# AdaLN attention block on one core: the prologue rebuilt around modulation vectors whose weights are the moving side

## Chip, core and metric

One core of a Trainium2 chip runs the whole block in one launch. The metric is the device time of an execution in microseconds (us). The median of three runs stands for the kernel; the profile shows one further execution.

## What is computed

The reference, cut to what matters here (two batches of 512 rows, width 512; 32 query heads in 8 groups with one key and one value head each, head size 128):

```python
mod = (silu(c) @ wmod).reshape(2, 6, 1, -1)          # c: 2x512, wmod: 512x3072
sa, ca, ga, sb, cb, gb = (mod[:, v] for v in range(6))
ga = sign(ga) * max(|ga|, 0.25); gb = sign(gb) * max(|gb|, 0.25)
h = layernorm(x) * (1 + ca) + sa
x = x + ga * attention(h)     # q, k, v = h @ W + b; rope on q and k; causal softmax; @ Wo + bo
h = layernorm(x) * (1 + cb) + sb
x = x + gb * ffn(h)           # linear layer plus two of eight low-rank experts
```

## The kernel before

All work is float32. A large product is made of three faster fp32r products (`three`, L364 to L366): each operand is split into a high and a low part, and high x high, high x low and low x high are added in PSUM. `project(g, b, k, bank)` makes one item, the 128 x 512 projection of one head in a batch, from four row tiles, so of 12 matmuls. The items of a group are K, V and four Q (`QS`). The small products of the modulation vectors, and the transposes, are plain float32 matmuls.

**Stages.** A prologue makes what the main loop needs for its first step. The loop runs over groups 0 to 6 (`Fori`), and group 7 follows written out, with the end of the block woven into its second batch. A group has eight slots: two batches (b) of four row tiles (i). In a slot TensorE computes the scores of the *next* slot, transposes the probabilities of this one, multiplies them by V and by Wo, and fills the gaps with projections for the batch ahead (`fill`). The engines have their own queues, each in the order of its written program, and wait on semaphores. Nothing is reordered by a scheduler.

**The prologue before** (up to the branch into the loop).
- *SyncE*, the only queue that issues loads here: c, wmod vectors 0 (into `rawo`) and 1 (into the two halves `ropeA` and `ropeB`), x of batch 0, the identity, biases, Wk, Wq, Wv of group 0. Further wmod vectors follow as buffers come free (`s_modp`), then x of batch 1, cos, sin and mask, Wo and eight loads of bo.
- *TensorE*: `vector(v)` (L469) multiplies wmod's 128x128 blocks as stationary weights by siluT as a moving operand of 2 columns: 16 matmuls a vector, accumulated in bank 5, each recorded in the profile as two passes. `turn_x(b)` (L489) transposes the normalised x, 16 matmuls a batch. The order is vectors 0, 1, x of batch 0, vector 2, K, vector 3, Q0, x of batch 1, V, Q1, Q2, Q3, the turn of V, vector 4, then K and Q0 of batch 1, three scores, vector 5, the last score.
- *VectorE*: statistics (L1180, L1186) and normalisation (L1193) of each batch, the split of the modulated h into `hThi` and `hTlo` (L1200, L1202), `rope` (three instructions, L1056 to L1060), and at the end `maximum` (L1074) and `invert` (L1080) for the first four scores, `copy_vectors` with the bounded gates (L1092 to L1101).
- *ScalarE*: six high parts of the weights (`whi`, L683), the modulation (L771), the high parts of rotated q and k (`qk_high`, L688), copies of V, four exponents (L702).
- *GpSimd*: rstd (L920), low parts of the weights (L894), for each item the second half of the rope (`rotate`, L902) and the low part (`qk_low`, L907), then the normalisation of the probabilities (L914).

**What waits for what around the change.** Projections go to banks 6 and 7 (`A_`, `B_`) alternately, so one starts when the rope two items back has left the bank (`s_rope`). A rope writes one of two pairs of buffers in `ropeA` and `ropeB`, and waits until `qk_low` two items back is done. The first fill in the loop, at the end of this chain, waits for the rope of Q0 of batch 1.

## Time and profile before

| | us |
|---|---|
| median of 3 runs | 911.76 (911.64 to 912.34) |
| the profiled execution | 910.55, of which its span 908.4 |
| TensorE busy | 875.2 (96% of the span) |
| VectorE busy | 632.2 (70%) |
| GpSimd busy | 516.7 (57%) |
| ScalarE busy | 407.7 (45%) |

Engine names in the rows are PE (TensorE; PEld is its weight load), DVE (VectorE), ACT (ScalarE), POOL (GpSimd) and SP (SyncE). PEclk is the clock that TensorE was granted as a share of 2.4 GHz. A row of the timeline gives start, duration, engine, line and operation, what is written and read, shapes and how many instructions it merges; in brackets stands how long the engine was idle before and what released it. Matmuls are pipelined, so the ones on record overlap: the step from one start to the next is what one costs in a dense run.

### The profile page before, as it was taken

The page shows a single profiled execution, that of the slowest core. Times are in us where ns is not written, and L with a number is a line of the kernel's source. Part 1 is how long each engine was busy: PE and PEld are TensorE (multiplying, and loading weights), DVE is VectorE, ACT ScalarE, POOL GpSimd, SP SyncE. Part 2 cuts the span into 40 slices and gives each one's busy share as a digit, 9 for nine tenths or more (in the row PEclk, how much of TensorE's full clock was granted, in tenths as well). Part 3 has the DMA queues.
Part 4 walks back from the last instruction along what each step waited for, and adds up shares of the span by engine and source line. Part 5 has one row for each costly group of instructions (what it writes and reads, how often), then busy time and mean ns, then how long its engine had stood idle before and what let it go on. Part 6 is the DMA issues. An engine that isn't in the chain of part 4 may idle for free.

```text
span 908.4 us, 14781 instructions
## 1 busy us (share of the span) xinstructions
PE 875.2 (96%) x4448; PEld 724.1 (80%) x4448; DVE 632.2 (70%) x1485; ACT 407.7 (45%) x1008; POOL 516.7 (57%) x520
## 2 busy tenths in 40 slices
PE   6999999999999999999999999999999999979987
PEld 6887888878787888788878888787878887868776
DVE  3566766777677767776767677776767677787786
ACT  2124444453535444545454444535354445544431
POOL 2245566566656565665665655656565655574563
PEclk9788999999999999999999999999999999988999
DMA  8517002010201010100100020101010101020001
GB/s 301 177 55 163 40 1 71 1 46 0 69 0 46 0 69 0 46 0 13 56 8 39 0 69 0 46 0 69 0 46 0 47 0 46 1 70 24 13 15 56
DMA packets 15351, 38.68 MB, mean 43 GB/s; under 512 B 2528, under 2 KB 3168, under 8 KB 13280
## 3 DMA queue, kind: packets, MB, share of 16 engines
q1 hardware_dynamic: 15328, 38.39, 12.8%
q8 instruction: 12, 0.20, 0.1%
q14 instruction: 11, 0.09, 0.0%
HBM read 36.29 MB, written 2.10 MB: 42 GB/s over the span
## 4 chain that ended last, share of the span: by engine, by line
PE 70%; DVE 12%; ACT 7%; issue 5%; POOL 4%; DMA 1%; SPq 0%; ACTq 0%; DVEq 0%; POOLq 0%
PE bank L364 20%; PE bank L366 19%; PE bank L365 19%; PE bank L409 7%; POOL ropeA L902 3%; ACT prob L702 2%; PE bank L469 2%; ACT pthi L708 2%; DVE ropeB L1060 1%; DVE ropeB L1058 1%; DMA acc<-in_x 1%; DVE bank L1074 1%; POOL qklo L907 1%; DVE wolo L1255 1%; DVE ropeA L1056 1%
## 5 line engine op out<-in xcount | busy, mean ns | idle before, releaser
L914 POOL TENSOR_TENSOR prob<-prob,rinv 128x128 f32<-128x128 f32 (+3 forms) x256 | 188.6, 757 | 166.4 <-DVE rinv L1080 166.0
L364 PE MATMUL bank<-hThi,wqkvhi 128*128 128x512 f32 (+1 forms) x448 | 180.6, 403 | 1.4 <-DVE ropeB L1060 1.1
L366 PE MATMUL bank<-hThi,wqkvlo 128*128 128x512 f32 (+1 forms) x448 | 175.3, 391 | 0.0
L365 PE MATMUL bank<-hTlo,wqkvhi 128*128 128x512 f32 (+1 forms) x448 | 175.2, 391 | 0.0
L702 ACT ACTIVATE prob<-bank,negmax 128x128 f32<-128x128 f32 (+3 forms) x256 | 134.4, 525 | 90.6 <-DVE negmax L1074 90.1
L902 POOL TENSOR_TENSOR ropeA<-ropeA,ropeB 128x512 f32<-128x512 f32 x80 | 103.1, 1289 | 104.0 <-DVE ropeB L1060 103.4
L1085 DVE TENSOR_TENSOR ptlo<-bank,pthi 128x512 fp32r<-128x512 f32 x160 | 109.5, 686 | 65.9 <-ACT pthi L708 65.8
L688 ACT ACTIVATE qkhi<-ropeA 128x512 fp32r<-128x512 f32 x80 | 50.5, 632 | 229.7 <-POOL ropeA L902 229.7
L1074 DVE CUSTOM_DVE_ANT_0 bank<-bank,const 128x128 f32<-128x128 f32 (+3 forms) x256 | 125.3, 496 | 21.9 <-PE bank L366 20.2
L907 POOL TENSOR_TENSOR qklo<-ropeA,qkhi 128x512 fp32r<-128x512 f32 x80 | 103.3, 1292 | 60.2 <-ACT qkhi L688 60.2
L364 PE MATMUL bank<-wohi,ctxhi 128*128 128x512 f32 x256 | 106.9, 418 | 3.4 <-DVE ctxlo L1248 1.2
L366 PEld LDWEIGHTS bank<-hThi,wqkvlo 128*128 128x128 f32 x448 | 86.6, 193 | 17.9
L365 PE MATMUL bank<-wolo,ctxhi 128*128 128x512 f32 x256 | 100.8, 394 | 0.0
L366 PE MATMUL bank<-wohi,ctxlo 128*128 128x512 f32 x256 | 100.5, 393 | 0.0
L364 PEld LDWEIGHTS bank<-hThi,wqkvhi 128*128 128x128 f32 x448 | 87.1, 194 | 16.5 <-DVE ropeB L1060 1.5
L409 PE MATMUL bank<-const,prob 128*128 128x128 f32 x640 | 98.2, 276 | 1.2 <-DVE ptlo L1085 1.2
L365 PEld LDWEIGHTS bank<-hTlo,wqkvhi 128*128 128x128 f32 x448 | 86.9, 194 | 14.2
L708 ACT ACTIVATE pthi<-bank 128x512 fp32r<-128x512 f32 x160 | 94.9, 594 | 5.3 <-PE bank L409 5.3
L364 PE MATMUL bank<-qkhi 128*128 128x128 f32 (+3 forms) x256 | 91.9, 359 | 4.1 <-ACT prob L702 2.5
L409 PEld LDWEIGHTS bank<-const,prob 128*128 128x128 f32 x640 | 74.3, 141 | 14.7 <-DVE vlo L1065 3.7
L366 PE MATMUL bank<-qkhi,qklo 128*128 128x128 f32 (+3 forms) x256 | 83.1, 324 | 0.0
L365 PE MATMUL bank<-qklo,qkhi 128*128 128x128 f32 (+3 forms) x256 | 82.7, 323 | 0.0
(150 smaller groups left out, 1491.0 us busy)
## 6 DMA issues: line engine op xcount, KB each, us to landing
rawq<-in_Wq SPq DMA_DIRECT2D x8, 1024.0 KB, 7.4
rawo<-in_Wo SPq DMA_DIRECT2D x8, 1024.0 KB, 4.8
rawo<-in_wmod SPq DMA_DIRECT2D x3, 1024.0 KB, 6.0
acc<-in_x SPq DMA_DIRECT2D x2, 1024.0 KB, 9.2
rawk<-in_Wk SPq DMA_DIRECT2D x8, 256.0 KB, 2.7
rawv<-in_Wv SPq DMA_DIRECT2D x8, 256.0 KB, 3.0
acc<-in_bo SPq DMA_DIRECT2D x8, 256.0 KB, 8.6
out<-acc SPq DMA_DIRECT2D x8, 256.0 KB, 2.0
```

The costliest lines, as they stand in the source:

```text
L364: nc.tensor.matmul(out, whi, xhi, start=start, stop=False)
L365: nc.tensor.matmul(out, whi, xlo, start=False, stop=False)
L366: return nc.tensor.matmul(out, wlo, xhi, start=False, stop=stop)
L409: last = nc.tensor.transpose(pt_bank[j % 2][:, h * P:(h + 1) * P], prob[i % 2][:, h, j * P:(j + 1) * P], ident)
L688: nc.scalar.activation(qkhi[:, b, r, :], ropeA[:, parity(b, r), :], ACT.Copy).then_inc(s_qkhi, 1)
L702: nc.scalar.activation(prob[i % 2][:, h, 0:(i + 1) * P], s_bank[h][:, 0:(i + 1) * P], ACT.Exp, bias=negmax[:, i % 2, h:h + 1], scale=-1.0, ...
L708: nc.scalar.activation(pthi[:, j, :], pt_bank[j % 2][:, :], ACT.Copy).then_inc(s_pthi, 1)
L902: nc.gpsimd.tensor_tensor(ropeA[:, q, :], ropeA[:, q, :], ropeB[:, q, :], ALU.add).then_inc(s_rot, 1)
L907: nc.gpsimd.tensor_tensor(qklo[:, b, r, :], ropeA[:, parity(b, r), :], qkhi[:, b, r, :].bitcast(F32), ALU.subtract).then_inc(s_qklo, 1)
L914: nc.gpsimd.tensor_tensor(p, p, rinv[:, i % 2, h:h + 1].to_broadcast([P, (i + 1) * P]), ALU.mult).then_inc(s_prob, 1)
L1074: nc.vector.tensor_tensor_reduce(out=s_bank[h][:, 0:w], in0=s_bank[h][:, 0:w], in1=mask[:, S - w:S], scale=-SCALE, scalar=3.0e38, op0=ALU. ...
L1085: nc.vector.tensor_tensor(ptlo[:, j, :], pt_bank[j % 2][:, :], pthi[:, j, :].bitcast(F32), ALU.subtract).then_inc(s_ptlo, 1)
```

## The change

The loop is untouched, but for one call moved into its last group. The prologue changes as follows.

1. *Vectors.* `vector_rows(v)` makes wmod the moving operand: four float32 matmuls of 512 columns, one for each quarter t of the contraction, with siluT (padded with zeros from 2 to 32 columns, `MPAD`) as weights. Quarter t writes partitions 32t to 32t + 31 of a bank. ScalarE copies the bank to `modrow`, and `vector_columns(v)` multiplies it in four 128-column blocks by `pick`, two columns that add the four quarters and turn the row into columns. Vectors alternate between banks 5 and 3.
2. *Loads.* x of batch 0 comes first, in four tiles with a semaphore each. wmod goes to `rawo`, a new buffer `wmx` and `prob[1]`, a load a vector. cos and sin are loaded apart from the mask, and bo in two halves.
3. *Order.* The transposes of x stand between the vectors; K's projection waits for h row tile by row tile. V is projected to bank 4, so three banks serve the projections; the other items of the prologue swap banks.
4. *LayerNorm of batch 1* is applied by ScalarE (scale rstd, bias `shift` = -mean x rstd, which VectorE computes in `centre`). That of batch 0 stays on VectorE and writes in place.
5. *Scores ahead of the last ropes.* VectorE takes the maxima and reciprocals of the first four scores before the ropes of K and Q0 of batch 1, GpSimd normalises before it rotates them, ScalarE takes the exponents before qkhi of K. TensorE computes three scores before Q0 of batch 1 and one after.
6. *Gates.* Each vector is copied to `modT` on its own; `bound_gates` runs in slot (0, 0) of the last group.

The core of the diff:

```diff
+                for t in range(NT):
+                    sp.dma_start(acc[:, t, :], xv[0][:, t, :]).then_inc(s_x[0][t], 16)
                 wm_load(0)
+                sp.dma_start(const[:, 3 * S:], consts[:, 3 * S:]).then_inc(s_ident, 16)
                 wm_load(1)
...
+                def vector_rows(v):
+
+                    pe.wait_ge(s_wm[v], 16)
+                    if v >= 2:
+                        pe.wait_ge(s_mod, v - 1)
+                    for t in range(KT):
+                        last = nc.tensor.matmul(modp[v % 2][t * MPAD:(t + 1) * MPAD, :], siluT[:, t, :], wmt[v][:, t, :],
+                                                start=True, stop=True)
+                    last.then_inc(s_modrow, 1)
+
+                def vector_columns(v):
+
+                    pe.wait_ge(s_rowcopy, v + 1)
                     for f in range(KT):
+                        last = nc.tensor.matmul(modp[v % 2][:, f * B:(f + 1) * B], modrow[:, f * P:(f + 1) * P], pick,
+                                                start=True, stop=True)
                     last.then_inc(s_modp, 1)
...
+                vector_rows(0)
+                pe.wait_ge(s_ident, 16)
+                turn_x(0, (0,))
+                vector_columns(0)
+                vector_rows(1)
+                turn_x(0, (1,))
+                vector_columns(1)
+                turn_x(0, (2, 3))
+                for t in range(KT):
+                    pe.wait_ge(s_hlo, t + 1)
+                    project(0, 0, K_, A_, range(t, t + 1))
                 project(0, 0, QS[0], B_)
+                vector_rows(2)
+                project(0, 0, V_, pt_bank[1])
+                vector_columns(2)
+                turn_x(1, (0, 1, 2))
                 pe.wait_ge(s_rope, 1)
+                project(0, 0, QS[1], A_)
+                vector_rows(3)
+                turn_x(1, (3,))
                 pe.wait_ge(s_rope, 2)
+                project(0, 0, QS[2], B_)
+                vector_columns(3)
+                turn_v(0, 0)
+                vector_rows(4)
                 pe.wait_ge(s_rope, 3)
+                project(0, 0, QS[3], A_)
+                vector_columns(4)
+                vector_rows(5)
                 pe.wait_ge(s_hlo, 2 * KT)
                 pe.wait_ge(s_rope, 4)
+                project(0, 1, K_, B_)
+                vector_columns(5)
                 for h in range(R - 1):
                     scores(0, 0, 0, h, first=True)
-                vector(5)
+                pe.wait_ge(s_rope, 5)
+                project(0, 1, QS[0], A_)
                 scores(0, 0, 0, R - 1, first=True)
...
+                def layer_norm():
+
+                    act.wait_ge(s_shift, 1)
+                    for t in range(NT):
+                        nc.scalar.activation(acc[:, NT + t, :], acc[:, NT + t, :], ACT.Identity,
+                                             bias=shift[:, t:t + 1], scale=rstd[:, NT + t:NT + t + 1])\
+                            .then_inc(s_xn, 1)
...
+                    if last and (b, i) == (0, 0):
+                        bound_gates()
```

TensorE's queue at the start of the prologue. Bank 5 holds the vectors, `rawo` and `ropeA`/`ropeB` wmod, `const` the identity or `pick`; "x15" is fifteen of the same. Before:

```order
L469 MATMUL bank5<-siluT,rawo 128x2 [waits s_wm0,s_silu]
L469 MATMUL bank5<-siluT,rawo 128x2 x15
L469 MATMUL bank5<-siluT,ropeA 128x2 [waits s_wm1]
L469 MATMUL bank5<-siluT,ropeA 128x2
L469 MATMUL bank5<-siluT,ropeB 128x2 x2
```

and after (`acc` is x, normalised in place):

```order
L475 MATMUL bank5<-rawo,siluT 32x512 [waits s_wm0,s_silu,s_pad]
L475 MATMUL bank5<-rawo,siluT 32x512 x3
L495 MATMUL bank0<-const,acc 128x128 [waits s_xn,s_ident]
L495 MATMUL bank0<-const,acc 128x128 x3
L483 MATMUL bank5<-const,modrow 128x2 [waits s_rowcopy]
L483 MATMUL bank5<-const,modrow 128x2 x3
L475 MATMUL bank3<-wmx,siluT 32x512 [waits s_wm1]
L475 MATMUL bank3<-wmx,siluT 32x512 x3
```

Sixteen matmuls of 2 columns a vector have become four of 512 columns and four of 2, and the transposes of x stand between them.

VectorE's queue at the end of the prologue (L1056 to L1060 before, L1103 to L1107 after are a rope; the ISA rows with negmax are a maximum). Before:

```order
L1056 SCALAR_TENSOR_TENSOR ropeA<-bank7,bq_sb,const 128x512 [waits s_proj,s_qklo]
L1058 SCALAR_TENSOR_TENSOR ropeB<-bank7,bq_sb,const 64x512
L1060 SCALAR_TENSOR_TENSOR ropeB<-bank7,bq_sb,const 64x512
L1074 ISA bank0,negmax<-bank0,const 128x128 [waits s_scores]
L1074 ISA negmax 128x1
L1074 ISA bank1,negmax<-bank1,const 128x128 [waits s_scores]
L1074 ISA negmax 128x1
L1080 RECIPROCAL rinv<-rowsum 128x2 [waits s_exp]
```

and after:

```order
L1121 ISA bank0,negmax<-bank0,const 128x128 [waits s_scores]
L1121 ISA negmax 128x1
L1127 RECIPROCAL rinv<-rowsum 128x2 [waits s_exp]
L1103 SCALAR_TENSOR_TENSOR ropeA<-bank7,bk_sb,const 128x512 [waits s_proj,s_qklo]
L1105 SCALAR_TENSOR_TENSOR ropeB<-bank7,bk_sb,const 64x512
L1107 SCALAR_TENSOR_TENSOR ropeB<-bank7,bk_sb,const 64x512
L1103 SCALAR_TENSOR_TENSOR ropeA<-bank6,bq_sb,const 128x512 [waits s_proj,s_qklo]
```

The ropes of K and Q0 of batch 1 have moved from ahead of the four maxima to behind them.

GpSimd's queue at the same place (L902 and L943 rotate, L907 and L948 make low parts, L914 and L955 normalise probabilities). Before:

```order
L902 TENSOR_TENSOR ropeA<-ropeA,ropeB 128x512 [waits s_rope]
L907 TENSOR_TENSOR qklo<-ropeA,qkhi 128x512 [waits s_qkhi]
L902 TENSOR_TENSOR ropeA<-ropeA,ropeB 128x512 [waits s_rope]
L914 TENSOR_TENSOR prob0<-prob0,rinv 128x128 [waits s_rinv]
L914 TENSOR_TENSOR prob0<-prob0,rinv 128x128
```

and after:

```order
L955 TENSOR_TENSOR prob0<-prob0,rinv 128x128 [waits s_rinv]
L955 TENSOR_TENSOR prob0<-prob0,rinv 128x128
L943 TENSOR_TENSOR ropeA<-ropeA,ropeB 128x512 [waits s_rope]
L948 TENSOR_TENSOR qklo<-ropeA,qkhi 128x512 [waits s_qkhi]
L943 TENSOR_TENSOR ropeA<-ropeA,ropeB 128x512 [waits s_rope]
```

The two rotations and the low part of K stand behind the normalisations and directly ahead of the loop.

## Rows read from the trace of the kernel before

**Rows 1.** The page, parts 1 and 2: busy us; 40 slices, tenths.

```profile
PE 875.2 (96%) x4448; PEld 724.1 (80%) x4448; DVE 632.2 (70%) x1485; ACT 407.7 (45%) x1008; POOL 516.7 (57%) x520
...
PEclk9788999999999999999999999999999999988999
```

**Rows 2.** Busy us of each engine in four stretches, then PEclk, DMA share, GB/s.

```profile
8.00:15.00 7.00, 7.00 (x34) 7.00 (x34) 1.86 (x4) 0.63 (x1) 0.00 (x0) 1.00 1.06 372
...
30.60:34.40 3.80, 3.80 (x12) 2.98 (x12) 2.60 (x10) 0.00 (x0) 1.02 (x1) 0.55 0.84 295
...
45.00:50.00 5.00, 5.00 (x31) 4.35 (x29) 4.87 (x7) 2.93 (x5) 1.75 (x2) 1.00 0.00 0
...
64.00:69.00 5.00, 5.00 (x15) 3.90 (x14) 0.91 (x2) 0.66 (x2) 1.28 (x1) 0.56 0.84 299
```

**Rows 3.** DMA issues between 3 and 4 us: KB, us to landing.

```profile
acc<-in_x SPq DMA_DIRECT2D x1, 1024.0 KB, 10.0
```

**Rows 4.** Timeline: the way of x of batch 0, and batch 1's normalisation.

```profile
13.13 2.47 DVE L1180 BATCH_NORM_STATS2 stats<-acc 128x6 f32<-128x512 f32 x4 [9.72 <-DMA acc<-in_x]
...
16.38 1.03 POOL L920 TENSOR_TENSOR rstd<-var,half 128x4 f32<-128x4 f32 x1 [15.53 <-DVE var L1188]
...
17.44 5.71 DVE L1193 TENSOR_SCALAR prob<-acc,mv,rstd 128x512 f32<-128x512 f32 x4 [1.22 <-POOL rstd L920]
...
33.84 1.92 DVE L1193 TENSOR_SCALAR acc<-acc,mv,rstd 128x512 f32<-128x512 f32 x4 [1.13 <-POOL rstd L920]
```

**Rows 5.** Timeline: vector 0 and vector 2 on TensorE.

```profile
7.86 6.96 PE L469 MATMUL bank<-siluT,rawo 128*128 128x2 f32 x32 [7.86 <-DMA rawo<-in_wmod]
...
26.74 3.98 PE L469 MATMUL bank<-siluT,rawo 128*128 128x2 f32 x32
```

**Rows 6.** Steps of matmuls: two of the chain (start, us), and L528's timeline.

```profile
31.10 0.43 PE bank L365
...
34.70 0.23 PE bank L365
...
775.63 1.05 PE L528 MATMUL bank<-const,vt 128*128 128x128 f32 x8
```

**Rows 7.** Timeline: modulation and split; waits up to 80 us (total, times, longest).

```profile
24.52 1.54 ACT L771 ACTIVATE prob<-bank,modT 128x512 f32<-128x512 f32 x2 [4.90 <-PE bank L489]
...
26.44 0.42 DVE L1200 CAST hThi<-prob 128x512 fp32r<-128x512 f32 x1
...
27.51 0.42 DVE L1200 CAST hThi<-prob 128x512 fp32r<-128x512 f32 x1
...
ACT qkhi L688 <- POOL ropeA L902: 34.4, 5, 15.4
```

**Rows 8.** Timeline: a rope and its rotation, last score's maximum, entry into the loop.

```profile
68.78 0.75 DVE L1056 SCALAR_TENSOR_TENSOR ropeA<-bank,bk_sb,const 128x512 f32<-128x512 f32 x1 [3.40 <-PE bank L366]
...
71.14 1.28 POOL L902 TENSOR_TENSOR ropeA<-ropeA,ropeB 128x512 f32<-128x512 f32 x1 [5.61 <-DVE ropeB L1060]
...
72.45 0.63 ACT L688 ACTIVATE qkhi<-ropeA 128x512 fp32r<-128x512 f32 x1 [7.79 <-POOL ropeA L902]
...
73.16 1.27 POOL L907 TENSOR_TENSOR qklo<-ropeA,qkhi 128x512 fp32r<-128x512 f32 x1 [0.74 <-ACT qkhi L688]
...
77.28 0.30 DVE L1074 CUSTOM_DVE_ANT_0 bank<-bank,const 128x128 f32<-128x128 f32 x1 [1.79 <-PE bank L366]
...
78.67 0.58 PE L364 MATMUL bank<-qkhi 128*128 128x256 f32 x1 [1.53 <-DVE modT L1092]
...
81.60 0.62 PE L364 MATMUL bank<-hThi,wqkvhi 128*128 128x512 f32 x1
```

**Rows 9.** Timeline: GpSimd in the loop's first slot, TensorE's next transposes.

```profile
79.13 1.27 POOL L907 TENSOR_TENSOR qklo<-ropeA,qkhi 128x512 fp32r<-128x512 f32 x1
...
87.34 2.04 POOL L914 TENSOR_TENSOR prob<-prob,rinv 128x256 f32<-128x256 f32 x2 [0.47 <-DVE rinv L1080]
...
90.73 0.60 PE L409 MATMUL bank<-const,prob 128*128 128x128 f32 x4
```

241 lines of the change are left out of this document (123 added, 118 removed).

## The prediction, made before the changed kernel was run

> **What bounds the kernel now.** I read the page first: TensorE is busy 96% of the span, and its digits are 9 nearly everywhere but in the first slices, where PEclk is low too [rows 1]. In the loop the engine is full, so the loop ends as early as it starts, and a change of the prologue is worth what it moves TensorE's start into the loop. Second, the stretches [rows 2]: the prologue runs to about 81.6 us, and in 30.6 to 34.4 us and 64 to 69 us the granted clock is 0.55, against 1.00 in 45 to 50 us. Half clock (1.2 GHz) follows each time on a run of 128x2 matmuls. Third, the timeline: the point that I compare is the first projection matmul inside the loop, at 81.60 us [rows 8], because from there TensorE hardly waits.
>
> Up to 30.6 us the prologue waits for data. x comes third behind two 1 MB pieces of wmod: it takes 10.0 us from issue to landing [rows 3]; statistics, rstd and four normalisations bring its end to 17.44 + 5.71 = 23.15 us [rows 4]. From 30.6 us TensorE is busy but for some 3 us, much of that at half clock.
>
> **The change, part by part.**
>
> *x ahead of wmod.* The first 1 MB was there at 7.86 us, when the first matmul on it started [rows 5], the third, x, at 13.13 [rows 4]: 2.64 us per MB, so the second at 10.5. With x first I put its last tile at 7.9 us, wmod's first vector at 10.5 and its second at 13.1. Statistics run per tile at 2.47/4 = 0.62 us, so they end at 8.5; the way to rstd takes 0.78 (16.38 less 13.13 + 2.47), rstd 1.06 up to the next engine's start, and four normalisations 4 x 0.48 = 1.9 (the second set's 1.92 [rows 4]; the first set's 5.71 ran against GpSimd, which is idle here). x is ready at 12.3 us, 11 us sooner. It isn't the end of the wait: TensorE still has vectors 0 and 1 first.
>
> *The vectors.* Before, one vector is 32 recorded matmuls of 2 columns: 6.96 us at the half pace, 3.98 at the full one [rows 5], 0.215 and 0.124 us each. (The clock row shows 1.00 in 8 to 15 us [rows 2], but the pace is that of half clock.) After, it is 8 recorded matmuls that move 512 columns into 32 partitions, and 8 of 2 columns. The second part is 8 x 0.124 = 1.0 us, or 1.7 at half clock. The first part no row shows. Bounds for a full-precision pass of 512 columns: below, the fp32r pass's step of 0.23 us [rows 6]; above, four times the step of a full-precision matmul with 128 columns, L528 [rows 6], (1.05 - 0.275)/7 = 0.111, so 0.444 us (0.275 is a matmul's own length there). All eight in series: 1.8 to 3.55 us. The four matmuls write four different quarters of the partitions, so they may also run side by side: two passes at 0.444, 0.9 us. I take 2.2 us, which is both near the lower bound in series and what a staggered overlap gives (a matmul's second pass beside the next one's first: 5 x 0.444). At half clock 4.4. A vector then costs 3.2 us against 3.98 at full clock: TensorE's own work hardly shrinks (6 x 0.8 = 5 us); the rest must come from clock and waits.
>
> A full set of 128x128 weights before and after each group could cost a pause: a matmul is 0.275 long where its step is 0.111, so 0.16 us; 12 times gives 1.9 us. I take nothing and keep it in the range. The Trainium skill (TensorEngine Tiling, Key Properties) says that a change of tiling mode drains the engine; by it the sum would be 1.9 us longer. No row here shows it.
>
> *Up to the K projection.* From 10.5: vector 0's rows 4.4 us (half clock) to 14.9; four transposes 0.9; its columns 1.7, to 17.5 (ScalarE's row copy hides behind the transposes); vector 1's rows 2.2 to 4.4; transposes 0.9; columns 1.7, at 22.3 to 24.5; then the copy into modT, a modulation of 0.77 and a split into high and low of 1.07 (26.44 to 27.51 us) [rows 7]: the K projection starts at 24.3 to 26.5, say 25.5, against 30.6 before. Twelve matmuls at half clock, 0.43 each [rows 6], end at 30.6.
>
> *From there at full clock*, in the order of the queue: Q0 2.7 (12 x 0.227), vector 2's rows 2.2, V 2.7, columns 1.0, twelve transposes 1.4, Q1 2.7, rows 2.2, four transposes 0.5, Q2 2.7, columns 1.0, turning V 0.5, rows 2.2, Q3 2.7, columns 1.0, rows 2.2, K of the second batch 2.7, columns 1.0, three scores 1.0: 32.4 us, so 63.0. Then Q0 of the second batch 2.7 and the last score 0.3: 66.0, and with small waits 66.5.
>
> *The new last link.* Before, the two last ropes stand ahead of the maxima on VectorE, under vector 5's matmuls. After, the last score is followed by its maximum, exponent and reciprocal (1.4 us: 77.28 to 78.67 before [rows 8]) and then by both ropes, 2 x 2.28 us (three pieces of about 0.76 from 68.78, the rotation that waits for them starting at 71.14), and the loop's first projection waits for the second rope to free its bank: 66.5 + 1.4 + 4.6 = 72.5 us. That is 9.1 us before 81.60. TensorE idles for most of those 6 us.
>
> *What the loop gives back.* Rotation, ScalarE's high part and the low part of the last Q0 follow the rope on GpSimd, as at 71.14, 72.45 and 73.16 before [rows 8], 3.3 us in all, with a K low part in between, so its low part ends some 4.5 us behind the first projection, where it ended at 79.13 + 1.27 = 80.4, 1.2 us ahead of it, before [rows 9]. GpSimd then owes the normalisations and one part of Wo; TensorE's next transposes came at 90.73 [rows 9], 9.1 us behind, with GpSimd about done at 87.34 + 2.04. The slack of this slot takes most of the 5.7 us; I charge 1.5. The idle before it lets the clock fall: some 3 us of work at half clock costs 1.5, of which half lies in the same slack: 0.7. Together 2.2.
>
> *At no cost:* the second LayerNorm on ScalarE (4 x 0.6 us; ScalarE stood idle up to 15.4 us before a qkhi [rows 7]; if the cover went, 2.4 us), the row copies (6 x 0.6, under projections except the first two, counted), the memset, the split of the constants, bo's loads in two halves. The transposes wait for ScalarE where VectorE did; the queue behind it there is qkhi of K, whose reader comes far later. Bounding the gates, five instructions on 16 columns, moves into the last group, with ScalarE waiting for it once; TensorE's fills cover it, and without them it costs up to 1 us, as much as four steps of 0.23.
>
> *Sum:* 910.55 (the profiled execution, 2.1 of it outside its span of 908.4) - 9.1 + 2.2 = 903.7; the median lies 1.2 above that execution, so 904.9.
>
> **The rivals.**
> A, the forecast: 905, from 901.5 to 908 (clock rising 2 us sooner or later, pauses 0 to 1.9, give-back 1 to 4).
> B, the four matmuls run wholly side by side: 0.9 instead of 2.2. Five vectors on the path save 1.3 to 2.6 each, 8 us: 897 (894 to 901). For it: different partitions, different weights. Against: each is two passes of one group, recorded in series for every other matmul of the trace. The Trainium skill (TensorE: Matmul & The Clock Gate, Part 3) reports three column tiles of 32 at 2.38 times the speed; by it an estimate of the rows part is 3.55/2.38 = 1.5 us, between A and B. No row here has such a tile.
> C, no overlap and the upper price: 3.55. Each of six vectors costs 1.35 more, the first two at half clock double: 8 to 9 us dearer before slack. About 1.5 come back because the clock then rises early: 911.5 (909 to 912.5).
> D, slower: the clock. Matmuls into 32 partitions and of 2 columns leave the clock at half as the 128x2 runs do now (0.55 in 30.6 to 34.4 [rows 2], after 3.98 us of them). Each us of the 32.4 us of work after 30.6 that runs at half clock takes one more. If a third does, A becomes 905 + 10.8 = 916. It decides from 7 us on, since that is A's gain; I put it at 916, up to 921 for half.
> E, the scores ahead of the ropes don't do what they say: the ropes land in TensorE's way and GpSimd's backlog costs 4 to 5 us rather than 2.2: 908.
>
> **How the numbers follow.** Chances: A 0.45, B 0.18, C 0.18, D 0.11, E 0.08. The time is A's, 905. The range 897 to 912 leaves out half of B's lower end (0.06) and D with a little of C (0.13). A difference of 0.2% (1.8 us) is about what a measurement of this kernel can tell. Faster by more: A, B, E and a third of C, 0.77; within: the rest of C, 0.12; slower: D, 0.11. The sign is surer than the size, which hangs on one price that no row shows.
>
> **What would show it.** In the profile after: the x statistics end near 8.5 us; vector 0's rows start near 10.5 (A: 4.4 us long; B: 2; C: 7). The K projection starts near 25.5. Later rows parts take 2.2 us at full clock. The granted clock stays 1.00 from about 31 us to 66. VectorE's last rope ends near 72.4, with TensorE idle ahead of the loop's first projection. In the first loop slots, waits of TensorE for GpSimd's prob or wolo of 1 to 2 us. Wrong would be: a rows part outside 1.5 to 3 us, half clock between 35 and 60 us, or a loop start whose lead is lost by 100 us.

## The result, and the profile after

The changed kernel takes 897.98 us (median of 4 runs, 896.66 to 902.7), the kernel before 911.74 beside it (911.64 to 912.34). The ratio is 0.986, with a 95% interval of 0.9837 to 0.9884. The gain is 13.8 us, twice the 6.8 of the forecast. The profiled execution took 896.66 us, of which its span is 894.8.

The page of the changed kernel, its busy times and clock slices, answers to [rows 1]:

```profile
PE 853.8 (95%) x4352; PEld 694.8 (78%) x4352; DVE 624.9 (70%) x1484; ACT 413.5 (46%) x1018; POOL 516.6 (58%) x521
...
PEclk9989999999999999999999999999999999979999
```

TensorE is busy 21.4 us less, and 96 recorded matmuls are gone. As before it is full outside the prologue; the saving is in the first 80 us.

The timeline of TensorE in the changed kernel up to 36 us (start, duration, engine, line, instructions merged, idle before and who ended it) answers to [rows 5]:

```profile
10.41 1.93 PE L475 MATMUL bank<-rawo,siluT 128*32 128x512 f32 x8 [10.41 <-DMA rawo<-in_wmod]
12.27 1.12 PE L495 MATMUL bank<-const,acc 128*128 128x128 f32 x4
13.18 1.29 PE L483 MATMUL bank<-const,modrow 128*128 128x2 f32 x8
14.40 1.07 PE L475 MATMUL bank<-wmx,siluT 128*32 128x512 f32 x8
...
19.49 0.50 PE L370 MATMUL bank<-hThi,wqkvhi 128*128 128x512 f32 x1 [0.53 <-DVE hTlo L1261]
...
22.73 0.50 PE L370 MATMUL bank<-hThi,wqkvhi 128*128 128x512 f32 x1 [1.22 <-DVE hTlo L1261]
...
24.89 0.50 PE L370 MATMUL bank<-hThi,wqkvhi 128*128 128x512 f32 x1 [1.20 <-DVE hTlo L1261]
...
28.52 1.06 PE L475 MATMUL bank<-prob,siluT 128*32 128x512 f32 x8
29.51 0.50 PE L370 MATMUL bank<-hThi,wqkvhi 128*128 128x512 f32 x1
...
34.29 1.05 PE L483 MATMUL bank<-const,modrow 128*128 128x2 f32 x8 [1.75 <-ACT modrow L783]
```

A vector's rows take 1.93 us at half the clock and 0.99 at full (28.52 to 29.51). The K projection starts at 19.49 us, where it was at 30.6 us. Two kinds of wait stand there that the kernel before did not have: 1.22 and 1.20 us for hTlo in the K projection, and 1.75 us for a row copy.

The entry into the loop: the last score's maximum and the two ropes on VectorE, then TensorE's first projection in the loop, from the timeline of both engines; it answers to [rows 8]:

```profile
58.90 0.30 DVE L1121 CUSTOM_DVE_ANT_0 bank<-bank,const 128x128 f32<-128x128 f32 x1 [2.05 <-PE bank L372]
...
59.86 0.75 DVE L1103 SCALAR_TENSOR_TENSOR ropeA<-bank,bk_sb,const 128x512 f32<-128x512 f32 x1
...
63.71 0.74 DVE L1107 SCALAR_TENSOR_TENSOR ropeB<-bank,bq_sb,const 64x512 f32<-64x512 f32 x1
...
64.59 0.79 PE L370 MATMUL bank<-hThi,wqkvhi 128*128 128x512 f32 x1 [2.02 <-DVE ropeB L1107]
```

The first projection in the loop starts at 64.59 us, against 81.60 [rows 8]: 17.0 us sooner. The spans differ by 13.6 us, so the loop gives 3.4 back. The stretches of the changed kernel (busy time of each engine, then the clock, DMA share and GB/s) show where the clock is missed; they answer to [rows 2]:

```profile
36.40:54.00 17.60, 17.60 (x103) 12.57 (x102) 12.23 (x20) 6.74 (x11) 7.44 (x6) 1.00 0.57 213
58.70:62.50 3.80, 2.33 (x14) 1.85 (x13) 3.02 (x7) 0.46 (x2) 1.04 (x3) 0.89 0.00 0
62.50:64.60 2.10, 0.08 (x2) 0.02 (x1) 2.07 (x4) 0.63 (x1) 1.36 (x2) 0.50 0.00 0
64.60:69.00 4.40, 3.77 (x9) 2.46 (x9) 1.31 (x6) 2.23 (x7) 3.41 (x3) 0.56 0.00 2
69.00:76.00 7.00, 6.69 (x27) 4.43 (x28) 4.57 (x13) 5.10 (x13) 5.96 (x6) 1.00 0.09 12
```

The clock holds through the prologue from 36 us, where before it stood at half after each vector (0.55 and 0.56 [rows 2]). It falls at about 61.7 us, where the steps of the score matmuls double, so ahead of the 2.02 us in which TensorE waits for the second rope (62.6 to 64.6), and half clock lasts 3.7 us into the loop. The kernel before was at half clock at its entry too (0.50 in 76 to 80 us), but only for 0.5 us beyond its first projection.

The same kernel, run and profiled again, gives 897.99 us but a different start. Its timeline on TensorE:

```profile
15.16 1.93 PE L475 MATMUL bank<-wmx,siluT 128*32 128x512 f32 x8
...
21.93 0.80 PE L370 MATMUL bank<-hThi,wqkvhi 128*128 128x512 f32 x1
```

Then the stretch of 14 to 18 us, first in this execution, then in the one above (TensorE, its weight loads, VectorE, ScalarE, GpSimd, the clock, DMA share, GB/s):

```profile
14.00:18.00 4.00, 4.00 (x19) 2.25 (x20) 0.17 (x1) 1.23 (x2) 1.27 (x1) 1.00 1.03 388
```

```profile
14.00:18.00 4.00, 3.60 (x29) 2.27 (x28) 0.33 (x2) 1.57 (x3) 1.28 (x1) 1.00 1.03 376
```

Here vector 1's rows still run at the half pace at 15.16 us, and so do the K projection's first matmuls at 21.93, a time at which the first profile was at full pace. The clock column says 1.00 in both, so early in the kernel the pace of matmuls has to be read, not that column. This profile has one wait for hTlo in the K projection, of 1.16 us, and not two. I use both profiles below: the first loop projection is at 64.59 us in one and 66.86 in the other, and the spans are 894.8 and 896.3.

### The profile page after: what moved, and what is told of

Its sections match the earlier page's. It is cut to its first block, busy times and chain, and to the rows that moved or that the text cites. A ratio compares the mean times of both kernels' runs of the same rounds, so it can differ in the third digit from the quotient of the medians.

```text
span 894.8 us, 14603 instructions
## 1 busy us (share of the span) xinstructions
PE 853.8 (95%) x4352; PEld 694.8 (78%) x4352; DVE 624.9 (70%) x1484; ACT 413.5 (46%) x1018; POOL 516.6 (58%) x521
## 4 chain that ended last, share of the span: by engine, by line
PE 71%; DVE 11%; ACT 7%; issue 5%; POOL 4%; DMA 1%; SPq 0%; ACTq 0%; DVEq 0%; POOLq 0%
PE bank L370 21%; PE bank L372 20%; PE bank L371 20%; PE bank L415 7%; POOL ropeA L943 3%; ACT prob L721 2%; ACT pthi L727 1%; POOL qklo L948 1%; DVE bank L1121 1%; DVE wolo L1315 1%; DVE ropeB L1107 1%; ACT ctxhi L842 1%; DVE ropeB L1105 1%; ACT wohi L854 1%; DMA rawo<-in_wmod 1%
## 5 line engine op out<-in xcount | busy, mean ns | idle before, releaser
L955 POOL TENSOR_TENSOR prob<-prob,rinv 128x128 f32<-128x128 f32 (+3 forms) x256 | 188.7, 758 | 166.2 <-DVE rinv L1127 165.9
L372 PE MATMUL bank<-hThi,wqkvlo 128*128 128x512 f32 (+1 forms) x448 | 173.4, 387 | 0.0
L371 PE MATMUL bank<-hTlo,wqkvhi 128*128 128x512 f32 (+1 forms) x448 | 173.3, 387 | 0.0
L943 POOL TENSOR_TENSOR ropeA<-ropeA,ropeB 128x512 f32<-128x512 f32 x80 | 102.9, 1286 | 93.0 <-DVE ropeB L1107 92.0
L948 POOL TENSOR_TENSOR qklo<-ropeA,qkhi 128x512 fp32r<-128x512 f32 x80 | 103.3, 1291 | 59.0 <-ACT qkhi L707 59.0
L371 PEld LDWEIGHTS bank<-hTlo,wqkvhi 128*128 128x128 f32 x448 | 85.6, 191 | 13.6
## 6 DMA issues: line engine op xcount, KB each, us to landing
rawo<-in_wmod SPq DMA_DIRECT2D x2, 1024.0 KB, 10.5
prob<-in_wmod SPq DMA_DIRECT2D x2, 1024.0 KB, 10.5
```

Source lines behind the costliest of these rows:

```text
L371: nc.tensor.matmul(out, whi, xlo, start=False, stop=False)
L372: return nc.tensor.matmul(out, wlo, xhi, start=False, stop=stop)
L943: nc.gpsimd.tensor_tensor(ropeA[:, q, :], ropeA[:, q, :], ropeB[:, q, :], ALU.add).then_inc(s_rot, 1)
L948: nc.gpsimd.tensor_tensor(qklo[:, b, r, :], ropeA[:, parity(b, r), :], qkhi[:, b, r, :].bitcast(F32), ALU.subtract).then_inc(s_qklo, 1)
L955: nc.gpsimd.tensor_tensor(p, p, rinv[:, i % 2, h:h + 1].to_broadcast([P, (i + 1) * P]), ALU.mult).then_inc(s_prob, 1)
```

## The experiments

In this table "first" is the start of the first projection inside the loop on TensorE, in the profiled execution, "rest" is the span less that.

| kernel | median, us | ratio to before (95%) | first | span | rest |
|---|---|---|---|---|---|
| before | 911.7 | 1 | 81.60 | 908.4 | 826.8 |
| changed | 897.98 | 0.986 (0.9837 to 0.9884) | 64.59 | 894.8 | 830.2 |
| changed, again | 897.99 | 0.986 (0.9827 to 0.9893) | 66.86 | 896.3 | 829.4 |
| e1, one quarter | 912.29 | 1.0021 (1.0002 to 1.0039) | 80.02 | 906.5 | 826.5 |
| e2, old vectors | 916.79 | 1.007 (1.0038 to 1.0103) | 80.89 | 910.3 | 829.4 |
| e3, ropes first | 897.46 | 0.9844 (0.9816 to 0.9872) | 69.07 | 896.9 | 827.8 |
| e5, norm on VectorE | 898.02 | 0.987 (0.9833 to 0.9907) | 67.40 | 895.2 | 827.8 |
| e6, wmod first | 905.32 | 0.9948 (0.9926 to 0.9971) | 76.08 | 906.9 | 830.8 |
| e8, before, x first | 911.93 | 1.001 (0.9995 to 1.0025) | 84.15 | 912.1 | 828.0 |
| e11, two banks | 898.11 | 0.9842 (0.9816 to 0.9869) | 66.76 | 897.2 | 830.4 |
| e7, gates early | 898.28 | 0.9836 (0.9817 to 0.9856) | 66.51 | 896.2 | 829.7 |
| e4, rope of K early | 894.82 | 0.983 (0.9799 to 0.9861) | 64.62 | 893.1 | 828.5 |
| e9, splits early | 892.74 | 0.9779 (0.975 to 0.9808) | 63.13 | 889.8 | 826.7 |
| e10, e9 and gates | 893.43 | 0.9778 (0.9744 to 0.9812) | 62.94 | 890.4 | 827.5 |

The kernel before was run beside each group: 910.62 us beside e1, e2, e4 and the changed kernel again, 910.64 beside e3, e5, e6 and e8, 912.85 beside e7, e9 and e10, 912.33 beside e11. Across groups, compare ratios.

### The changed kernel again

> The changed kernel once more, as the control for the runs beside it. Every theory expects 898 us (896.7 to 899), a ratio of 0.986, and the profile of the first look: each rows part 0.95 us at full clock and 1.9 at half, K projection from 19.5 us, first projection in the loop near 64.6 us. One of its four earlier runs took 902.7; if that comes again the kernel has a spread of its own that the one before doesn't have, and I expect its place in the last group, where the clock was at half longer than before (0.74 against 0.83 over 20 us).

It gave 897.99 us, as shown above.

### e1: the four quarters in one tile

The question that decided the forecast was what four matmuls into four quarters of the partitions cost. This version adds all four up in the same quarter; the row copy and the columns part then read 32 rows instead of 128.

```diff
-                        last = nc.tensor.matmul(modp[v % 2][t * MPAD:(t + 1) * MPAD, :], siluT[:, t, :], wmt[v][:, t, :],
-                                                start=True, stop=True)
+                        last = nc.tensor.matmul(modp[v % 2][0:MPAD, :], siluT[:, t, :], wmt[v][:, t, :],
+                                                start=t == 0, stop=t == KT - 1)
...
```

> The changed kernel, with the four matmuls of a vector adding up in one quarter of the partitions instead of writing four quarters, so that they can't run side by side. The columns part then reads 32 rows instead of 128; the output stays the same. Theory S (the four run side by side, each recorded pass lasts about 0.44 us): the rows part grows from 0.95 to 3.5 us at full clock, 7 at half; five of them lie in TensorE's line, so 12 to 15 us later at the loop's start and about 911 us. Theory P (the passes themselves are short, 0.23 us or less a pass): at most 1.8 us a rows part, 0.9 more each, about 903 us; with a pass at 0.12 nothing changes, 898.

It took 912.29 us: 14.3 more than the changed kernel and no better than the kernel before. The timeline of TensorE in e1:

```profile
10.61 5.85 PE L475 MATMUL bank<-rawo,siluT 128*32 128x512 f32 x8 [10.61 <-DMA rawo<-in_wmod]
...
18.11 3.62 PE L475 MATMUL bank<-wmx,siluT 128*32 128x512 f32 x8
...
21.67 0.66 PE L495 MATMUL bank<-const,acc 128*128 128x128 f32 x4
```

The same eight recorded passes, with the same weights and as many columns, take (21.67 - 18.11) = 3.56 us instead of 0.99. A pass costs 0.445 us, and in four quarters four of them share that time. This decides for the matmuls running side by side. (e1 also adds the four up, which the changed kernel doesn't; that this is what slows them is unlikely, since 0.445 is the 0.444 that the prediction worked out for a pass from matmuls of another line, but it wasn't tried apart.) TensorE's extra work is 2.57 us a vector at full clock, 15.4 us for six, and 14.3 come out in the medians: most of what a vector costs lies on the path. How much exactly isn't shown: e1's ten runs lie between 908.3 and 914.4, and its profiled execution is the lowest of them, 10.2 us of span above the changed kernel again, with the first loop projection 13.2 us later.

### e2: the old vectors in the new order

```diff
-                    for t in range(KT):
-                        last = nc.tensor.matmul(modp[v % 2][t * MPAD:(t + 1) * MPAD, :], siluT[:, t, :], wmt[v][:, t, :],
-                                                start=True, stop=True)
-                    last.then_inc(s_modrow, 1)
...
+                        for t in range(KT):
+                            last = nc.tensor.matmul(modp[v % 2][:, f * B:(f + 1) * B], wmt[v][:, t, f * P:(f + 1) * P],
+                                                    siluT[:, t, 0:B], start=t == 0, stop=t == KT - 1)
```

> The changed kernel with the old form of the vectors alone: wmod's blocks are the weights again, 16 matmuls of 2 columns a vector in place of four of 512 and four of 2, no row copies. Loads, order, three banks, LayerNorm and scores stay as changed. Theory V (the form is what pays, by work and by clock): a vector takes 4.0 us at full clock instead of 1.95, 6.9 instead of 3.2 at half, and the clock falls after each as it did before; 6 x 2 us of work and 5 to 8 us of clock, so 912 to 916 us, no faster than the kernel before. Theory O (the new order pays by itself): 903 to 906, with the clock at full from 36 to 54 us all the same.

It took 916.79 us (911.5 to 921.47), 6.2 more than the kernel before beside it. The timeline of TensorE in e2, and two of its stretches:

```profile
10.32 6.96 PE L476 MATMUL bank<-siluT,rawo 128*128 128x2 f32 x32 [10.32 <-DMA rawo<-in_wmod]
...
32.36 0.64 PE L370 MATMUL bank<-hThi,wqkvhi 128*128 128x512 f32 x1 [1.95 <-DVE hTlo L1242]
...
37.49 3.63 PE L476 MATMUL bank<-siluT,prob 128*128 128x2 f32 x32
```

```profile
30.00:36.00 6.00, 4.05 (x11) 2.90 (x10) 5.90 (x12) 0.99 (x2) 2.37 (x3) 0.72 0.69 141
60.00:64.00 4.00, 4.00 (x18) 3.35 (x16) 1.05 (x2) 0.63 (x1) 2.16 (x2) 0.59 0.95 331
```

So the new order without the new vectors is worth nothing, and in the median it loses 6 us. Where these go is not shown: the profiled execution (912.17) is the second lowest of seven, its first loop projection comes at 80.89 us and so no later than before, and its rest is 2.6 us longer. Vectors 0 and 1 take 6.96 and 6.83 us at half the pace, from 10.32 us on, ahead of x's transposes and the K projection. Half clock returns as well, but not behind each vector, as the expectation had it: the 0.72 goes with the wait of 1.95 us at 32.36, with the vectors long done, behind vectors 2 (37.49) and 3 the clock is 1.00, and only behind vector 4 is it 0.59.

### e6 and e8: x first, in either kernel

e6 is the changed kernel with wmod's first two loads ahead of x again. e8 is the kernel before with x ahead of them:

```diff
+                sp.dma_start(acc[:, 0:NT, :], xv[0]).then_inc(s_x[0], 16)
                 wm_load(0)
                 wm_load(1)
-                sp.dma_start(acc[:, 0:NT, :], xv[0]).then_inc(s_x[0], 16)
```

> The changed kernel with wmod's vectors 0 and 1 loaded ahead of x of batch 0, as before the change; x still comes in four tiles. Vector 0's rows start at 7.9 us instead of 10.4, vector 1's at 10.5; x lands at 13.1 and is normalised by 17.9 instead of 11.1, and TensorE's queue has the first transposes ahead of vector 0's columns. Theory X (the load order pays): K's projection starts at 24 instead of 19.5 us and the kernel takes 902 us. Theory D (it is absorbed by later waits, for Wq, Wv and wmod's third vector): 899 or less.

> The kernel before with one edit, x of batch 0 loaded ahead of wmod's first two vectors, in one load. In the kernel before, the vectors at half pace are 13.7 us of TensorE's line; they now start at 10.5 us instead of 7.9, end at 24.2, and x is ready long before. Theory X (waiting for x was the loss of the first 30 us): 3 to 7 us faster, 905 to 908. Theory V (the vectors fill that time, so the load order is worth nothing without them): 0 to 1.5 us slower, 911 to 913.

e6 took 905.32 us, 7.3 more than the changed kernel; e8 took 911.93, within the error of the kernel before. The timeline of TensorE in e6:

```profile
7.13 1.94 PE L475 MATMUL bank<-rawo,siluT 128*32 128x512 f32 x8 [7.13 <-DMA rawo<-in_wmod]
18.65 1.09 PE L495 MATMUL bank<-const,acc 128*128 128x128 f32 x4 [9.58 <-DVE acc L1245]
```

With short vectors and wmod first, TensorE waits 9.58 us for x. In e8 the vectors fill that time: they run from 9.63 to 23.3 us at the half pace, so x, normalised at 13.0 us, waits for them. The vectors and the loads are one change: the new load order alone is worth nothing (e8), all but the load order 0.5% (e6), all but the new vectors is 0.7% slower than before (e2), and together they give 1.4%. The new vectors in the old order and with the old loads were not tried.

### e5, e3 and e11: parts that are worth nothing alone

e5 puts the LayerNorm of batch 1 back on VectorE:

```diff
-                layer_norm()
...
-                centre()
+                dve.wait_ge(s_rstd, 2)
+                for t in range(NT, 2 * NT):
+                    nc.vector.tensor_scalar(acc[:, t, :], acc[:, t, :], mv[:, t, 0:1], rstd[:, t:t + 1],
+                                            ALU.subtract, ALU.mult).then_inc(s_xn, 1)
```

> The changed kernel with its fourth item undone: the LayerNorm of batch 1 is applied by VectorE, where the kernel now computes the shift, in four instructions (1.9 us alone, up to 5.7 against GpSimd's weight splits), and ScalarE's four are gone. Theory L (VectorE's chain rope K, LayerNorm, rope Q0, split is the line there): 2 to 5 us slower, 900 to 903. Theory F (it was free either way, TensorE has its waits elsewhere): within 1 us of 898.

It took 898.02 us: the step is free on either engine. e3 puts the last two ropes back ahead of the maxima, and so their rotations on GpSimd ahead of the normalisations and qkhi of K on ScalarE ahead of the exponents. TensorE's queue stays as changed. The edit on VectorE:

```diff
+                rope(0, 1, K_, B_)
+                rope(0, 1, QS[0], A_)
                 for h in range(R):
                     maximum(0, 0, 0, h)
...
-                rope(0, 1, K_, B_)
-                rope(0, 1, QS[0], A_)
```

> The changed kernel with its fifth item undone: on VectorE the ropes of K and Q0 of batch 1 stand ahead of the four maxima again, GpSimd rotates before it normalises, ScalarE makes qkhi of K ahead of the exponents. TensorE's queue stays as changed (three scores, Q0, the last score). Theory N (the scores ahead are worth little, since the ropes then follow them): 0 to 1 us slower than the control's 898, because the second rope waits for Q0's projection and the maxima for the rope, but GpSimd enters the loop without a backlog. Theory W (item 5 pays): 3 to 4 us slower, 901 to 902.

It took 897.46 us, the same as the changed kernel. The timeline of TensorE in e3 shows the price moved, not removed:

```profile
63.91 0.44 PE L370 MATMUL bank<-qkhi 128*128 128x128 f32 x1 [3.33 <-ACT prob L721]
...
65.84 0.58 PE L370 MATMUL bank<-qkhi 128*128 128x256 f32 x1 [1.05 <-ACT prob L721]
```

TensorE waits 3.33 us ahead of the last score, where the changed kernel waits 1.5 to 2 us ahead of the first loop projection. Its first projection comes 2.2 us later (69.07 against 66.86), but its rest is 1.6 us shorter (827.8 against 829.4). I put that down to the ropes and low parts that are already done there, which is argued and was not tried.

e11 takes the third projection bank away: V goes to bank 6, and the items from Q1 on change over between banks 6 and 7.

```diff
-                project(0, 0, V_, pt_bank[1])
+                pe.wait_ge(s_rope, 1)
+                project(0, 0, V_, A_)
...
-                pe.wait_ge(s_rope, 1)
-                project(0, 0, QS[1], A_)
+                pe.wait_ge(s_rope, 2)
+                project(0, 0, QS[1], B_)
```

> The changed kernel with its third projection bank taken away (part of item 3): V is projected to bank 6 once the rope of K has left it, and the later projections of the prologue change over between banks 6 and 7, so Q1 waits for the rope of Q0 instead of that of K, and Q2 for ScalarE's copy of V. Theory O (the third bank is worth nothing by itself): the rope of K ended at 30.07 us where V's first matmul came at 29.51 (32.34 against 31.78 in the second profile of the changed kernel), so V starts 0.6 to 0.7 us later, and the wait of 1.75 us for the row copy behind it takes that up; Q1 came 4 us behind the rope of Q0 and Q2 6 us behind the copy of V: within 0.5 us of the changed kernel, ratio to the kernel before 0.984 to 0.987. Rival T (the projections do wait on banks): each of V, Q1 and Q2 is a wait of its own, together 1 to 2.5 us: 899 to 900.5, ratio 0.987 to 0.989.

It took 898.11 us, ratio 0.9842. The timeline of TensorE in e11 shows the wait that the bank saves, and the one that pays for it:

```profile
32.31 0.50 PE L370 MATMUL bank<-hThi,wqkvhi 128*128 128x512 f32 x1 [0.56 <-DVE ropeB L1108]
...
36.47 0.72 PE L483 MATMUL bank<-const,modrow 128*128 128x2 f32 x5 [1.14 <-ACT modrow L784]
```

V waits 0.56 us for the rope, and the row copy's wait shrinks from 1.76 to 1.14.

### e7: the gates bounded in the prologue again

```diff
                 rope(0, 1, QS[0], A_)
+                bound_gates()
...
-                    if last and (b, i) == (0, 0):
-                        bound_gates()
```

> The changed kernel with one step of the change undone: the bounding of gates 0 and 1 on VectorE stands at the end of the prologue again, and not in the last group's first slot. By the traces the lead over the kernel before is 15.1 us at 765 us and 13.6 at the end, so 1.5 us is lost in the last group, where the changed kernel's clock stays at 1.2 GHz from 796 to 805 us (before: 812 to 818) and TensorE waits 0.4 us for vlo behind the bounding of gates. Theory P (the loss is the bounding step: it delays vlo, and the pause tips the clock): the loss goes, and the step costs its 0.3 to 0.4 us in the prologue at most: 896.3 to 897.0 against 898.0. Rival Q (the loss is the phase in which TensorE's waits of the last group fall, and the step has no part in it): 897.8 to 898.4, with the half clock still about 9 us long in 790 to 810 us.

It took 898.28 us. By its ratio (0.9836) it might be 0.2% better than the changed kernel, but the intervals overlap, so nothing is shown for either by this run; e10 below repeats the question on another version. The question came from this stretch of the last group, in the changed kernel:

```profile
794.00:798.00 4.00, 1.99 (x5) 1.55 (x6) 2.94 (x12) 2.19 (x8) 0.62 (x2) 0.69 0.61 160
798.00:802.00 4.00, 4.00 (x19) 3.89 (x18) 3.25 (x7) 1.33 (x4) 3.88 (x6) 0.50 0.61 233
802.00:806.00 4.00, 4.00 (x16) 3.37 (x15) 2.17 (x12) 1.12 (x4) 0.98 (x1) 0.53 0.00 0
```

Behind a wait of 2.5 us for an exponent the clock stays at half. A stretch of 4 us with clock c has 2 x (1 - c) x 4 us at half: 2.5 + 4.0 + 3.8 = 10.2 us here. The same place of the kernel before (810 to 822 us) reads:

```profile
810.00:814.00 4.00, 3.17 (x16) 2.87 (x17) 2.64 (x11) 3.06 (x10) 2.15 (x4) 0.82 0.91 274
814.00:818.00 4.00, 4.00 (x18) 3.60 (x17) 3.31 (x9) 0.20 (x1) 3.32 (x4) 0.50 0.11 43
818.00:822.00 4.00, 4.00 (x22) 3.50 (x21) 2.55 (x9) 2.16 (x6) 0.00 (x0) 0.83 0.26 66
```

That is 6.8 us. e7 has 6.9 (0.69, 0.50, 0.95), but the changed kernel profiled again has 6.8 as well (0.82, 0.50, 0.83), with the gates where the change put them. So how long the clock stays down there differs between executions of one kernel, and the position of the gates doesn't set it. The expectation of 9 us at half clock for the rival was wrong in this, its time was right.

### e4: the rope of K ahead of the maxima

The ropes wait behind the last score, but K of batch 1 is projected long before. e4 takes its rope ahead of the maxima, and only Q0's behind them; GpSimd and ScalarE take K's steps earlier to match.

```diff
+                rope(0, 1, K_, B_)
                 dve.wait_ge(s_const, 16)
                 for h in range(R):
                     maximum(0, 0, 0, h)
...
-                rope(0, 1, K_, B_)
```

> The changed kernel with the rope of K of batch 1 moved on VectorE from behind the four maxima to ahead of them, its rotation on GpSimd ahead of the normalisations, its high part on ScalarE ahead of the last exponent and its low part between the two pairs of normalisations. In the changed kernel two ropes (4.6 us) follow the last reciprocal while TensorE waits, and VectorE was idle for 2.0 us ahead of the last maximum. Theory R (those ropes are the last link before the loop): the loop's first projection starts 2.2 us sooner, GpSimd enters the loop 2.5 us sooner, and the clock is not at half there: 895 us, ratio to the control 0.996 to 0.998. Theory G (GpSimd or the slack of the loop's first slot decides): no change beyond 0.5 us.

It took 894.82 us, 3.2 less than the changed kernel again beside it, and the four runs of each don't overlap (894.46 to 894.99 against 896.23 to 898.18). The timeline of VectorE and of TensorE in e4, then a stretch:

```profile
62.05 0.17 DVE L1130 RECIPROCAL rinv<-rowsum 128x2 f32<-128x2 f32 x1 [0.53 <-ACT prob L721]
62.13 0.75 DVE L1106 SCALAR_TENSOR_TENSOR ropeA<-bank,bq_sb,const 128x512 f32<-128x512 f32 x1
...
64.62 0.41 PE L370 MATMUL bank<-hThi,wqkvhi 128*128 128x512 f32 x1
```

```profile
64.00:68.00 4.00, 2.81 (x16) 2.00 (x14) 1.81 (x6) 2.19 (x7) 2.57 (x2) 1.00 0.00 2
```

With the last reciprocal at 62.05, as in the second profile of the changed kernel (62.06), the projection comes at 64.62 instead of 66.86, without a wait, and the clock stays at 1.00. The start differs once more: in this profile the projections of K and Q0 run at half clock up to about 32 us (0.75 in 28 to 36 us; e7's has 0.78 there), the waits for hTlo are three of 0.5 us, and that for the row copy is gone. So a profile's time of the first loop projection holds the luck of its start, and the medians decide.

### e9 and e10: the splits and the row copy out of the way

e9 is e4 with the two new waits of the K projection and V's columns addressed, on ScalarE's queue alone:

```diff
                 row_copy(1)
+                whi(0, QS[0])
                 modulate(0)
...
+                row_copy(2)
                 layer_norm()
                 qk_high(0, 0, K_)
-                row_copy(2)
```

> This is e4_rope_k_early with two more steps moved on ScalarE, nothing added or left out: the high part of the first query projection's weights is taken ahead of the modulation of x (so GpSimd can split it early), and the copy of the third modulation vector's row goes ahead of the second LayerNorm. In the changed kernel's trace the K projection runs from 19.49 to about 28.5 us with two waits of TensorE for hTlo (1.22 and 1.20 us); they fall together with two GpSimd splits (20.85 for 1.28, 22.30 for 1.53), beside which VectorE's own steps took 1.81 and 1.51 us instead of 0.69 and 0.42. Then TensorE waits 1.75 us at 34.29 for the row copy behind LayerNorm. Theory G (GpSimd's splits hold VectorE up, and the LayerNorm holds the copy): the first wait goes, the second shrinks by half or more (the split of the value weights still falls there), the wait of 1.75 goes: 1.2 + 0.6 + 1.75 = 3.5 us earlier on TensorE by 36 us, of which the later links (GpSimd and VectorE between 36 and 60 us) let through two thirds or all: 891.3 to 892.5, against 894.8 of e4. Rival N: the links behind 36 us are GpSimd's or VectorE's and eat it: within 0.5 us of 894.8. Rival W: the raw query weights (issued at 5.78, 1 MB, 10.6 us to landing) have not landed by 16.1, ScalarE waits for them ahead of the modulation, and the K projection starts up to 1 us later: 892.5 to 894.

It took 892.74 us beside 912.85 of the kernel before: 0.9779. First VectorE and GpSimd in the changed kernel's K projection, then VectorE in e9:

```profile
20.87 1.81 DVE L1261 TENSOR_TENSOR hTlo<-prob,hThi 128x512 fp32r<-128x512 f32 x1
22.60 1.51 DVE L1259 CAST hThi<-prob 128x512 fp32r<-128x512 f32 x1
...
20.85 1.28 POOL L935 TENSOR_TENSOR wqkvlo<-rawq,wqkvhi 128x512 fp32r<-128x512 f32 x1 [5.05 <-ACT wqkvhi L702]
22.30 1.53 POOL L935 TENSOR_TENSOR wqkvlo<-rawv,wqkvhi 128x512 fp32r<-128x512 f32 x1 [0.16 <-ACT wqkvhi L702]
```

```profile
23.66 0.69 DVE L1265 TENSOR_TENSOR hTlo<-prob,hThi 128x512 fp32r<-128x512 f32 x1
24.27 1.51 DVE L1263 CAST hThi<-prob 128x512 fp32r<-128x512 f32 x1
```

A low part that takes 0.69 us alone took 1.81 beside GpSimd's split, and the cast 1.51 instead of 0.42. In e9 the first of the two is back at 0.69, the second, beside the split of V's weights, still at 1.51. On TensorE the waits in the K projection shrink to one of 0.19 us, and the wait for the row copy is gone: this is theory G's account, though 892.74 lies just above its range and inside rival W's. W's cause isn't there: ScalarE takes the query weights' high part at 18.00 us without a wait, and the modulation waits for vector 1 up to 20.26. The K projection itself starts at 22.28 us and at half the pace. The Trainium skill (SBUF — State Buffer, Who interferes with whom) says that VectorE and GpSimd share one pair of ports, and that the later of the two blocks until the other's instruction is over. By that rule VectorE stands still for up to a whole split, and the trace agrees: 1.12 us more beside a split of 1.28.

> e9_split_early with the bounding of gates 0 and 1 at the end of the prologue. Theory P of e7_gates_early: 0.5 to 1.5 us less than e9_split_early. Rival Q: within 0.5 us of it, either way.

e10 took 893.43 us, ratio 0.9778, 0.7 more than e9 beside it where theory P wanted 0.5 to 1.5 less. No gain shows, though with runs that spread over 5 us one of 0.5 us can't be ruled out. e9 and e10 are the fastest versions. e9's gain over e4 is larger than the 1.5 us by which its first projection is earlier (63.13 against 64.62): its rest is 1.8 us shorter too. Its clock is 1.00 from 60 to 72 us as in e4's, so that is not the reason. The traces show the place: the turn of V in the last group comes at 749.07 us in e4 and at 747.50 in e9, still 1.6 apart, and from there to the end e4 takes 144.0 us and e9 142.3, with 13.5 and 6.9 us at half clock. The changed kernel's two profiles differ there too (144.9 and 144.2 us, 13.7 and 10.2 at half), so these 1.7 us may be the execution's and not the version's. e4 and e9 were not run side by side.

## Why the prediction was right, and where it was short

The sign and the mechanism were right. The range held the time by 1 us at its lower edge, and the size went the way of rival B, whose 897 was nearly met. Two terms of the sum were mis-sized (the rows part and the clock ahead of 30.6 us), and two waits were missing. B's number is in part luck: the new waits and the last group took back what the early clock gave. By the prediction's own signs the forecast A failed in its main price, since "a rows part outside 1.5 to 3 us" was to be wrong, and it took 0.99.

*x ahead of wmod:* right within 1.2 us. Forecast 12.3 us for x normalised and 10.5 for vector 0's start; measured 11.1 (9.17 + 1.92) and 10.41.

*The vectors:* the term that was mis-sized. The upper bound of a pass was right, 0.444 us against 0.445 in e1; the overlap was not, and 0.99 us lies below the 1.8 to 3.55 of "all eight in series". "I take 2.2 us" assumed a staggered overlap; the four tiles overlap fully, 0.99 us at full clock and 1.93 at half, so rival B's 0.9. The argument against B, that every other matmul of the trace has its two passes in series, did not bear on it: each matmul's passes may be in series and still four matmuls side by side. The estimate from the Trainium skill (TensorE: Matmul & The Clock Gate, Part 3) was 3.55/2.38 = 1.5 us for three tiles; four tiles give 3.56/0.99 = 3.6 times, more than that page's figure for three would suggest. The Trainium skill (TensorEngine Tiling, Key Properties) also says that tiles operate independently; the trace agrees, and the forecast did not weigh it. Pauses for the change of tiling, put at 0 to 1.9 us: two passes at 0.445 are 0.89, and 0.99 elapse between the start of the rows and the next projection, so 0.1 us on the way out. On the way in, the rows start 0.32 us behind the last projection matmul (28.20 to 28.52) where e2's vector of 128x128 weights starts 0.23 behind it (37.26 to 37.49): 0.09 more. That is 0.2 us a vector or 1.1 us in all. The Trainium skill names a drain at such a change (TensorEngine Tiling, Key Properties); the trace agrees that there is a price, a little over half of the 1.9 that the range allowed and the sum put at nothing.

*Up to the K projection:* 25.5 forecast, 19.49 and 21.93 measured. Short rows on the first two vectors give 2.5 us (1.93 for 4.4) and 0.3 to 3.3 (1.07 or 1.93 for 2.2 to 4.4). The clock is most of the rest: the forecast kept half clock up to 30.6 us, as in the kernel before, and in the first profile the pace rose at about 14 us, in the second within the K projection. Rival C had this thought ("the clock then rises early") and the forecast didn't.

*From there at full clock:* from the K projection's start to the last score's end the forecast had 41.0 us (25.5 to 66.5), measured 39.2 (19.49 to 58.7). Four rows parts at 1.2 less save 4.8. Against that come 1.2 us in the K projection and Q0 (9.0 us, forecast 5.1 + 2.7: the clock saved 2.4, but the waits for hTlo cost 2.4, and the first tiles follow the splits at 1.07 us a tile, not at 0.68), and 1.75 us for the row copy, which "At no cost" had put under the projections: it stands behind the LayerNorm on ScalarE, started at 30.30 and 2.94 us long. The wait for hTlo could have been read ahead of the run: the first set of four normalisations took 5.71 us against 1.92 because of GpSimd, and the prediction says so under [rows 4], but it did not ask what else on VectorE would meet GpSimd's splits when all moved forward. Rival D, half clock after such matmuls, did not happen in either profile: 1.00 from 36 to 58 us. It isn't ruled out by the form of the vectors alone, since e6, with the same vectors, has 0.50 in 44 to 48 us. The full clock from 30.6 us on, which the forecast counted on, is a large part of the gain: the kernel before is at half clock for 23 us between 28 and 81.6 us (by its stretches of 4 us), which is up to 11 us of time.

*The new last link:* right, 6.0 us forecast from the last score's end to the loop's projection, 5.9 measured (58.7 to 64.59). But e3 shows that the scores ahead of the ropes are worth nothing, and e4 that one of the two ropes need not be in that link at all. What the forecast took as given, both ropes behind the maxima, was the part worth looking at.

*What the loop gives back:* 2.2 forecast, 3.4 and 2.6 measured (17.0 less 13.6; 14.7 less 12.1). The size is near, the parts were weighed the wrong way round. The forecast had 1.5 for GpSimd's backlog, with waits of TensorE of 1 to 2 us for prob or wolo, and 0.7 for the clock. No such wait stands between 65 and 110 us (one of 0.4 us for prob comes at 60.83, ahead of the first projection). What stands there are waits of 0.4 and 0.3 us (0.4 and 0.6 in the second profile) for an exponent and a low part, the first of which ScalarE makes behind a high part that waited for GpSimd, so the backlog is there, but small; and 3.7 us (3.2) at half clock, which cost 1.8 us (1.6), where the kernel before lost some 0.2. The idle of 2 us is not what tips the clock: it fell ahead of it, and e5, with 2.37 us of it, keeps 1.00 up to 72 us. In e4 and e9, without the wait, it stays up at the entry; in e10, without it as well, it falls at 67.5 us. What decides it stays open. Both profiles of the changed kernel have given back 1.9 us by the turn of V in the last group, and the rest, 1.5 us in the first and 0.7 in the second, goes behind it, as these rows of the turn of V show, of the kernel before and of the first profile of the changed kernel:

```profile
764.96 0.60 PE L383 MATMUL bank<-const,vt 128*128 128x128 f32 x4
```

```profile
749.88 0.60 PE L389 MATMUL bank<-const,vt 128*128 128x128 f32 x4
```

The lead is 15.1 us there and 13.6 at the end. The forecast had no such term.

*At no cost:* right for the LayerNorm itself (e5) and, as far as the runs resolve it, the gates (e7, e10), wrong for the row copy behind it.

*Sum* with measured terms: 910.55 - 17.0 + 3.4 = 896.95, for an execution of 896.66. It tests little, since the 3.4 was read as what is left of 17.0. Of the 7.9 us between 17.0 and the forecast's 9.1, some 6.0 lie ahead of the K projection and 1.9 behind it.

## What to carry to other kernels

A load moved ahead is worth nothing while the engine that sets the end is busy with something else (e8); it pays once that work is short (e6). When a price hangs on whether matmuls into different quarters of the partitions overlap, a kernel that sends them to one quarter measures it. When steps move, look for each of VectorE's steps at what GpSimd does beside it, and for each small copy on ScalarE at what is queued ahead of it; with the rope of K out of the last link, these took the ratio from 0.986 to 0.978.
